# Four convolution layers as one composed 9-tap kernel per sample, in an adaLN-attention-FFN kernel on one core

### What does this kernel compute?

```python
TYPES = ('same', 'upsample', 'same', 'downsample')   # K = 3 taps, 32 -> 32 channels
def _layer(x, style, w, b, mw, mb, typ):
    s = style @ mw.T + mb
    weight = SCALE * w * s[:, None, :, None]
    demod = rsqrt(sum(weight * weight, axis=(2, 3)) + EPS)
    weight = weight * demod[:, :, None, None]            # one weight per sample
    if typ == 'same':         out = conv(x, weight) + b
    elif typ == 'upsample':   out = blur(conv_transpose(x, weight, stride 2) + b, 2 * BLUR_K)
    elif typ == 'downsample': out = conv(blur(x, BLUR_K), weight, stride 2) + b
    return out
...
h = chain(x, cond)                       # four _layer calls, no nonlinearity between them
y = x + attention(h) @ w_out.T + b_out
out = y + ffn(chain2(y, cond))           # ffn: kernel, bias, lora_A/B picked by gate, shared lora
```

### Which lines change?

The weights of the four layers are composed on the chip, from the last layer to the first, into one kernel of nine taps per sample (four output phases x 32 channels wide). For a quarter of the samples (8 at a time) the steps are PX (demodulation of layer 4), CP, CQ, CR (through layers 3, 2, 1), each a TensorE product and a VectorE scaling; the taps go to DRAM and come back as a band matrix `wc`. L4 then is the only layer on the data: three products a sample on the shifted input. A small direct chain EA to ED runs the four layers on seven positions at the ends and middle of each sample and gives the first row, the last row and the constant of all other rows, which `tokens_out` adds from a table. The high halves of the tokens move from VectorE to ScalarE, and the residual is kept phase by phase.

```diff
-        order = of(0, "PA.0 PB.0 L1.0 PC.0 L2.0 L2.1 L1.2 L3.0 L2.2 L2.3 L4.0 L4.1 L3.2") + of(1, "PA.0")
-        order += of(0, "L1.4 QK.0 V.0 V.1 L4.2 L2.4 L4.3 L2.5 SC.0 L1.6 L3.4 L2.6 SC.1")
...
+        order = of(0, "PA.0 PB.0 PX.0 CP.0 CQ.0 CR.0 EA.0 EB.0 EC.0 ED.0") + of(1, "PA.0 PB.0")
+        order += of(0, "PX.1 CP.1 CQ.1 CR.1 L4.0 L4.1 QK.0 V.0 V.1 PX.2 L4.2 L4.3 CP.2 SC.0 CQ.2 SC.1 CR.2")
+        order += of(0, "QK.2 PV.0 V.2 OUT.0 L4.4 SC.2 PV.1 V.3 L4.5 OUT.1 PX.3 SC.3 CP.3")
+        order += of(0, "QK.4 CQ.3 PV.2 V.4 CR.3 OUT.2 SC.4 PV.3 V.5 L4.6 L4.7 OUT.3 SC.5")
+        order += of(0, "QK.6 PV.4 V.6 OUT.4 SC.6 PV.5") + of(1, "PX.0") + of(0, "V.7") + of(1, "CP.0") + of(0, "OUT.5")
+        order += of(1, "CQ.0") + of(0, "SC.7 PV.6") + of(1, "CR.0 EA.0") + of(0, "OUT.6") + of(1, "EB.0")
+        order += of(0, "PV.7") + of(1, "EC.0") + of(0, "OUT.7")
+        order += of(1, "ED.0 PX.1 L4.0 L4.1 CP.1 LORA.0 CQ.1 LORA.1 CR.1 LORA.2 PX.2 LORA.3 L4.2 L4.3 CP.2 AX.0 Y.0 CQ.2 EA.1 "
+                       "Y.1 EB.1 CR.2 AX.2 PX.3 EC.1 Y.2 CP.3 ED.1 Y.3 CQ.3 CR.3 L4.4 L4.5 AX.4 Y.4 Y.5 L4.6 L4.7 AX.6 "
+                       "Y.6 Y.7")
@@ SyncE: the taps by way of DRAM, and the table of end rows @@
+            def store_taps(c, h):
+                sp.wait_ge(qc_ready, quarter(c, h))
+                sp.dma_start(taps_d[c, h, 0:8].rearrange("(t j) i n -> (j i) t n", t=2),
+                             qc[:, 0:2].rearrange("p t b o -> p t (b o)")).then_inc(q_out, 16)
+                sp.dma_start(taps_d[c, h, 8], qc[0:32, 2].rearrange("p b o -> p (b o)")).then_inc(q_out, 16)
+            def load_taps(c, h):
...
+                    done(sp, ("L4", c, 2 * h - 1) if h else ("L4", 0, G - 1))
+                sp.wait_ge(q_out, 32 * quarter(c, h))
+                for p in range(PH):
+                    sp.dma_start(wc[32 * p:32 * p + 32, p:p + QT, :],
+                                 taps_d[c, h, 0:QT].rearrange("j i n -> i j n")).then_inc(wc_in, 16)
...
+                for row, e in ((0, 0), (127, 2)):
+                    sp.dma_start(table[row:row + 1, g % 2].rearrange("p b s o -> p b (s o)"), ends[e:e + 1]
+                                 ).then_inc(tab_in[g % 2], 16)
+                sp.dma_start(table[1:127, g % 2].rearrange("p b s o -> p b (s o)"),
+                             ends[1].partition_broadcast(126)).then_inc(tab_in[g % 2], 16)
@@ TensorE: composition, one layer on the data @@
+            def demod_rows(step, c, h):
...
+                mm(a[:, 0:QW], scale32, d4diag[:, :, :], start=True, stop=True).then_inc(acc_ready, 1)
+            def taps_up3(step, c, h):
...
+                for i in range(2):
+                    last = mm(a[:, QW * i:QW * i + QW], c3[i], p4[:, i], start=True, stop=True)
+            def taps_up2(step, c, h):
...
+                for o in range(2):
+                    for i in range(2):
+                        last = mm(a[:, QW * o:QW * o + QW], cu[:, i, o].rearrange("p a b -> p (a b)"), p3[:, i],
+                                  start=i == 0, stop=i == 1)
+            def taps_up1(step, c, h):
...
+                mm(a[:, 0:QW], c1_b0, p2[:, 1], start=True, stop=True)
+                mm(a[:, QW:2 * QW], c1_a1, p2[:, 0], start=True, stop=False)
+                mm(a[:, QW:2 * QW], c1_b1, p2[:, 1], start=False, stop=True)
+                mm(b[0:32, 0:QW], c1_a2, p2[:, 0], start=True, stop=True).then_inc(acc_ready, 2)
-            def layer4(step, c, g):
+            def layers(step, c, g):
...
+                pe.wait_ge(wc_in, 64 * quarter(c, g // 2))
                 for b in range(GB):
                     o = a[:, 128 * b:128 * b + 128]
-                    for i, z in enumerate((z3[:, 0, g % 2, b, 1:1 + M], z3[:, 1, g % 2, b, 1:1 + M], halo[:, g % 2, b, :])):
-                        last = mm(o, z, t4[:, i].rearrange("p a b -> p (a b)"), start=i == 0, stop=i == 2)
+                    at = C * (GB * (g % 2) + b)
+                    for i in range(3):
+                        last = mm(o, z[:, b, i:i + 128], wc[:, 8 - 4 * i:12 - 4 * i, at:at + C], start=i == 0, stop=i == 2)
@@ VectorE: scalings of the composition, tokens, order of the work @@
+            def last_taps(step, c, h):
...
+                tt(xq[:, :, :], a[:, 0:QW].rearrange("p (b o) -> p b o", b=QB), per_batch(tabA[:, c, 2], c, h, (128, QB, C), 0, 1),
+                   ALU.mult).then_inc(xq_ready, 1)
...
+                tt(p4[:, :, :, :], tt4[:, :, :].unsqueeze(2).broadcast_to((128, 2, QB, C)),
+                   xq[:, :, :].unsqueeze(1).broadcast_to((128, 2, QB, C)), ALU.mult).then_inc(p4_ready, 1)
+            def scaled_taps(step, c, h, dst, layer, ready):
+                a = filled(dve, step)
+                tt(dst[:, :, :, :], a.rearrange("p (t b o) -> p t b o", t=2, b=QB),
+                   per_batch(tabA[:, c, layer], c, h, (128, 2, QB, C), 1, 1), ALU.mult).then_inc(ready, 1)
+            def tokens_out(step, c, g):
+                a = filled(dve, step)
+                dve.wait_ge(tab_in[g % 2], 48 * (4 * c + g // 2 + 1))
+                for b in range(GB):
+                    last = stt(cT[:, g % HG, :, C * b:C * b + C], a[:, 128 * b:128 * b + 128].rearrange("p (s o) -> p s o", s=PH),
+                               const[:, C_ROW:C_ROW + 1], table[:, g % 2, b], ALU.mult, ALU.add)
+                last.then_inc(ct_ready, 1)
...
                 elif kind == "PB":
                     tables(step, c)
+                    if c == 0:
+                        diagonal(0, 0)
+                        tap_sums(0, 2)
+                    else:
+                        diagonal(0, 1)
+                        split_weights(0)
+                        split_weights(1)
@@ ScalarE @@
-                    if g == 6:
+                    if g == 7:
                         act.wait_ge(lora_in, 16 * 7)
...
+                elif kind == "L4" and c == 0:
+                    act.wait_ge(ct_ready, nth(0, g))
+                    copy(cH[:, g % HG], cT[:, g % HG]).then_inc(ch_ready, 1)
```

More of the change, by code:

```diff
@@ L28 @@
 M = L // PH
-MP = M + 2
+XW = M + 2
 G, GB = 8, 4
 HG = G // 2
+NQ, QB = 4, 8
+QW = QB * C
 NL = 4
 TILE_B = (5, 4, 7, 6)
+SLOTS, QT = 12, 9
+EC, EW = 7, 9
 HEADS, HD = 32, 16
@@ L48 @@
 C_SEL = C_MASK + 8
[L49 to L57, removed]
+C_ROW = C_SEL + C
+C_SCALE = C_ROW + 8
+N_CONST = C_SCALE + 8
+W_T, W_UP = 0, TAPS * NL * C
+W_T1 = W_UP + TAPS * C
+W_T3, W_T3B = W_T1 + PH * C, W_T1 + 2 * PH * C
+W_C3 = W_T3B + PH * C
+W_C1 = W_C3 + 2 * PH * C
+W_B4 = W_C1 + 3 * PH * C + C
+N_W = W_B4 + C
+S_T, S_MB = NL * PH * C, NL * PH * C + B
+S_W = S_MB + NL
+S_CB = S_W + TAPS * NL * C
+N_S = S_CB + NL
 def shape_constants():
@@ L70, in shape_constants @@
     out[:, C_SEL:C_SEL + C] = np.tile(np.eye(C), (4, 1))
+    out[1:127, C_ROW] = 1.0
+    out[:, C_SCALE:] = SCALE
     return out
@@ L294, in build @@
         assert len(exp_after) == len(norm_after) == len(turn_after) == G
+        split_after = {max(order.index(("L4", 1, g)), order.index(("Y", 1, g - 2)) if g >= 2 else 0): g for g in range(G)}
+        assert len(split_after) == G
         def bank(step, i=0):
@@ L310, in filled, with done, quarter, half @@
             return bank(step, i)
+        def done(eng, step):
+            eng.wait_ge(acc_ready, first_use[step] + banks_of[step[0]])
         def nth(c, g):
             return 8 * c + g + 1
[L316 to L338, removed]
+        def quarter(c, h):
+            return NQ * c + h + 1
+        def half(c, k):
+            return c + k + 1
+        def half_size(c):
+            return B if c == 0 else B // 2
         def readers(step):
@@ L345, in readers @@
                 "PB": lambda: [(var_read, c + 1)],
[L346 to L349, removed]
+                "PX": lambda: [(xq_ready, quarter(c, g))],
+                "CP": lambda: [(p3_ready, quarter(c, g))],
+                "CQ": lambda: [(p2_ready, quarter(c, g))],
+                "CR": lambda: [(qc_ready, quarter(c, g))] * 2,
+                "EA": lambda: [(z1e_ready, half(c, g))],
+                "EB": lambda: [(z2e_ready, half(c, g))] * 2,
+                "EC": lambda: [(z3e_ready, half(c, g))] * 2,
+                "ED": lambda: [(eout_ready, half(c, g))],
                 "L4": lambda: [(ct_ready, nth(c, g))],
@@ L398, in _ @@
+            for g in range(G):
+                first_input(g)
+            sp.dma_start(chs[1][:, :], chain_s[1]).then_inc(chs_in[1], 16)
             sp.dma_start(bqk[:, :], bqk_d).then_inc(wide_in, 16)
@@ new lines, in _ @@
+            for h in range(1, NQ):
+                load_taps(0, h)
+                for g in (2 * h, 2 * h + 1):
+                    load_table(0, g)
+                for g in (2 * h - 2, 2 * h - 1):
+                    residual_input(g)
+                if h + 1 < NQ:
+                    store_taps(0, h + 1)
+            residual_input(6)
+            residual_input(7)
+            done(sp, ("CR", 0, NQ - 1))
+            sp.wait_ge(t2_ready, 12)
```

(224 more changed lines are left out.)

775 lines of the change are left out of this document (369 added, 406 removed).

### What does the profiler show before the change?

The page is one execution under the profiler, slowest core; times in us unless marked ns, Lnnn a source line. Parts: engine busy times, 40 slices in busy tenths (PEclk is TensorE's granted clock), DMA queues, the critical chain, the costliest instruction groups (busy, mean ns, idle before and its releaser), DMA issues.

```text
span 378.6 us, 6181 instructions
## 1 busy us (share of the span) xinstructions
PE 346.8 (92%) x2400; PEld 225.7 (60%) x2400; DVE 294.9 (78%) x504; ACT 141.3 (37%) x322; POOL 133.7 (35%) x153
## 2 busy tenths in 40 slices
PE   4999879999999999998697698999989999999996
PEld 3234629873696748967496235338479854375673
DVE  4778997168786999599999999999997735567461
ACT  1337570156953018300103025877440063550500
POOL 5322672808019630478005607232364000033000
PEclk9879998999999999999899699999999999999999
DMA  7838210000000001000300001028110011000001
GB/s 223 336 108 301 89 45 13 0 2 0 2 2 0 30 0 58 2 2 2 104 28 2 1 28 57 0 64 321 70 57 29 2 56 57 1 28 29 28 29 55
DMA packets 15581, 21.39 MB, mean 56 GB/s; under 512 B 2112, under 2 KB 10304, under 8 KB 15040
## 3 DMA queue, kind: packets, MB, share of 16 engines
q1 hardware_dynamic: 15264, 17.39, 13.7%
q10 hardware_dynamic: 288, 3.61, 2.4%
HBM read 16.79 MB, written 4.19 MB: 55 GB/s over the span
## 4 chain that ended last, share of the span: by engine, by line
PE 54%; DVE 31%; ACT 5%; DMA 4%; issue 3%; POOL 1%; SPq 1%; POOLq 0%; ACTq 0%; DVEq 0%
PE acc L576 18%; PE acc L541 6%; PE acc L495 6%; DVE pblk L1133 5%; PE acc L557 3%; PE acc L476 3%; DMA lbT<-in_lora_bT 3%; PE acc L479 2%; ACT z1b L710 2%; DVE S L1120 2%; PE acc L608 2%; PE acc L659 2%; PE acc L509 2%; DVE taps L968 2%; PE acc L635 2%
## 5 line engine op out<-in xcount | busy, mean ns | idle before, releaser
L816 POOL TENSOR_TENSOR km<-kT,const 128x1024 f32<-128x1024 f32 x32 | 63.0, 1970 | 77.3 <-DVE kT L1092 59.4
L710 ACT ACTIVATE z<-acc,tabB,tabA 128x128 f32<-128x128 f32 x176 | 64.8, 459 | 45.0 <-PE acc L495 23.1
L1133 DVE STREAM_TRANSPOSE pblk<-S 32x512 f32<-32x512 f32 x64 | 45.0, 703 | 1.2
L860 POOL TENSOR_TENSOR z<-z,edge 32x4 f32<-32x4 f32 x16 | 5.2, 324 | 110.3 <-DVE z L1048 56.3
L710 ACT ACTIVATE z1b<-acc,tabB,tabA 128x128 f32<-128x128 f32 x64 | 23.3, 476 | 54.7 <-PE acc L479 54.7
L576 PE MATMUL acc<-cH,wH 128*128 128x256 f32 x128 | 38.0, 297 | 5.8 <-DVE cL L1070 5.8
L541 PE MATMUL acc<-t,z 128*128 128x128 f32 x256 | 39.2, 276 | 0.1
L576 PE MATMUL acc<-cH,wL 128*128 128x256 f32 x128 | 37.6, 294 | 0.0
L576 PE MATMUL acc<-cL,wH 128*128 128x256 f32 x128 | 37.5, 293 | 0.0
L635 PE MATMUL acc<-woT,oT 128*128 128x512 f32 x64 | 31.9, 645 | 6.1 <-ACT oT L774 6.1
L541 PEld LDWEIGHTS acc<-t,z 128*128 128x128 f32 x256 | 34.3, 192 | 4.0 <-issue 3.6
(11 more groups left out here) (144 smaller groups left out, 727.4 us busy)
## 6 DMA issues: line engine op xcount, KB each, us to landing
wqkvT<-in_w_qkvT ACTq DMA_DIRECT2D x1, 3072.0 KB, 10.1
xp<-in_xph SPq DMA_DIRECT2D x8, 256.0 KB, 4.6
xres<-in_x SPq DMA_DIRECT2D x8, 256.0 KB, 4.9
scratch<-xs SPq DMA_DIRECT2D x8, 256.0 KB, 2.0
xp<-scratch SPq DMA_DIRECT2D x32, 64.0 KB, 2.1
out<-xs SPq DMA_DIRECT2D x8, 256.0 KB, 2.0
woT<-in_w_outT SPq DMA_DIRECT2D x1, 1024.0 KB, 7.4
kff<-in_ffn_w SPq DMA_DIRECT2D x1, 1024.0 KB, 4.9
```

Of the source, the lines that this page charges most:

```text
L710: last = nc.scalar.activation(dst[:, b, pad:pad + M], a[:, M * b:M * b + M], ACT.Identity, bias=tabB[:, layer, at:at + 1], scale=tabA[:, l ...
L816: tt(km[:, t], kT[:, t, g % 2, :].unsqueeze(1).broadcast_to((128, 8, 128)), mask, ALU.mult).then_inc(km_ready[t], 1)
L1133: last = v.transpose(pblk[q, r2, :, 32 * b:32 * b + 32], S[q, g % 2, 512 * r2:512 * r2 + 512].rearrange("p (h k) -> p h k", k=C))
```

### What were the times without the change?

| | median of the runs 380.63 us | span of the profile 378.6 us |
|---|---|---|
| TensorE (PE) busy | | 346.8 us, 92%, 2400 matmuls |
| VectorE (DVE) busy | | 294.9 us, 78%, 504 instructions |
| ScalarE (ACT) busy | | 141.3 us, 37%, 322 |
| GpSimd (POOL) busy | | 133.7 us, 35%, 153 |
| chain of waits | | PE 54%, DVE 31%, ACT 5%, DMA 4%, issue 3% |

### Faster or slower?

Run time went up by 13.7%.

The changed kernel took 433.52 us in the median of four runs (431.13 to 438.73); the kernel before took 380.16 us beside it. The ratio is 1.137, with a 95% interval of 1.128 to 1.146: 53 us slower. The profiled execution has a span of 429.6 us.

The account below looks back on a forecast made before the run. The prediction took TensorE to bound the kernel where the change acts: 380.6 - 37 (layers) + 15 (later start) = 359, less about 15 (VectorE's stage, ScalarE copy), plus about 7 (new waits): 351 us, range 333 to 369.

Parts of the forecast that it names:

- 38 us of products for eight compositions: On TensorE, eleven products 256 wide per quarter of 8 samples, 4.7 us a quarter, times eight quarters: 38 us added.
- 11 us for the end chains: On TensorE, the end chains' added work, by the prediction's own estimate about 11 us.
- 15 for a later start: At the start, the first attention product comes at 71 us instead of 56.37, 15 later, behind compositions, tap store and load.
- 7 for all later waits: After the start, new waits of the second chain's turns and tap loads add about 7 us.
- TensorE's work that left was set equal to time won: Net about 52 us of TensorE work leaves; after the first attention product about 72 us of layers remain for 109, 37 less.
- The 15 us counted for VectorE's stage and for a ScalarE copy: VectorE-limited stage, and a ScalarE copy no longer waiting for lora weights ahead of the last output: about 15 us less.
- the mechanism of the other side: Serial compositions at both chains' starts, late taps and tables: 50 us of waiting, ending near 390 us; slower given 0.10.
- VectorE's relief: VectorE, limiting 180 to 220 us, loses layer scaling and shift copies, gains some four evictions near 0.69 us per quarter.

### Why was the prediction wrong?

The main cause of the 53 us: the steps that the change adds cost 93 us, and the layers that it takes away gave back 41. The composed kernel replaces layers on the data, with which TensorE was busy for 93% of the attention stage, by short chains in which every step waits for the step before it: of the 93 us, 42 are waits between TensorE and VectorE and the taps' way by DRAM, which make no product, 29 the end chains with their table, and 21.5 the products and scalings of six compositions. Put back piece by piece, from a kernel that has only the one layer on the data and one composition per chain:

| kernel | us | added |
|---|---|---|
| one layer on the data, one composition per chain, no end rows | 338.8 | |
| + the end chains and their table | 368.0 | 29.1 |
| + TensorE's products of the other six compositions, without waits | 388.0 | 20.0 |
| + VectorE's scalings of these, without waits | 389.5 | 1.5 |
| + the waits between the two, and the stores of the taps | 418.1 | 28.7 |
| + reading the band back for each quarter (the change, median of three runs) | 431.4 | 13.3 |
| the kernel before | 380.2 | |

The kernel before took 380.1 us beside four of these kernels and 381.3 beside the two without waits, so 20.0 and 28.7 are uncertain by about 1 us. Another order of putting back could share the sum out otherwise.

Two steps of the prediction failed. The first is its price of the new steps. It counted some 38 us of products for eight compositions, 11 us for the end chains, and for latency 22 us: 15 for a later start and 7 for all later waits. The products cost less than it said (20.0 us for six of the eight, where its price makes 28). The latency cost more: the turns between TensorE and VectorE with the stores measured 28.7 us and the reading back of the band 13.3, 42 us where 22 stood. The end chains cost 29.1 us where 11 stood; TensorE was busy with them for 23.2 us (289.3 - 266.0; some 6 us of it the lower clock, by the estimate below), and they are four turns in a row, at the start (the first attention product comes 15.7 us later with them, 73.1 against 57.4 us) and again in the tail (15.1 us).

The second, and the larger, is that TensorE's work that left was set equal to time won, up to the work that had been done before the first attention product. Of 80.8 us of TensorE's busy time that left in the kernel with the one layer alone, 41.3 became time. By the forecast's own prices that kernel would have taken some 290 us (351 without the 22, the 11 and the 28 for six compositions); it took 338.8, and these 49 us are more than half of the 80 between forecast and measurement. The attention stage, 228.9 us before, did not go below 197.7 us whatever was left out. What holds it there was not tried, so this cause stays open: its chain of waits shows VectorE's softmax and transposes and GpSimd's masked keys by turns with TensorE. The 15 us counted for VectorE's stage and for a ScalarE copy were not tried alone either.

Two things that the estimate lacked stand in the trace of the first attention product, which was put at 71 us and came at 84.8. VectorE's tables for the second chain met a long GpSimd subtraction: two operations of 0.23 and 0.29 us took 3.3 and 3.5 us, 6.3 us more in all. And TensorE, idle between the turns, was granted less clock, in these stretches of 20 us (columns as in the stages above):

```profile
20.00:40.00 20.00, 14.00 (x47) 7.88 (x46) 6.42 (x15) 0.00 (x0) 10.52 (x26) 0.89 0.45 138
40.00:60.00 20.00, 6.62 (x34) 5.62 (x26) 13.93 (x26) 3.06 (x3) 6.89 (x2) 0.50 0.19 43
60.00:80.00 20.00, 12.62 (x54) 9.03 (x55) 9.96 (x15) 0.00 (x0) 0.00 (x0) 0.67 0.07 19
```

At the granted clock of 0.50, the lower of its two levels, a step of eight matmul records took 3.75 us where it takes 1.92 in the tail. The Trainium skill, in TensorE: Matmul & The Clock Gate, Part 1: The HAM clock gate, has the idle array at 1.2 GHz and the busy one at 2.4; the trace agrees, with 0.50 in a stretch in which TensorE was busy for 6.6 of 20 us, and 1.00 in the tail of the kernel before, busy for 95%. In the first composition, from 20 to 34 us, the same step took 3.77 us although the trace gives a granted clock of 1.00 there; that is not explained.

Over the whole span the mean granted clock fell from 0.973 to 0.879. Read in slices of 2 us, TensorE's busy time multiplied by the clock that was missing (one minus the granted share) sums to 32 us, against 9 in the kernel before: as an estimate, the lower clock lengthened TensorE's work by some 23 us, not all of it on the path. Between the kernels without the waits and with them it makes some 5 (25 against 30 us) of the 28.7. So the lower clock comes with the waits and adds to them, but is not the whole loss.

A cure by order alone was tried: with the second quarter's composition put behind the first attention product, that product started at 73.3 us, but the kernel took 442.0 us; the next groups then waited for their band (23.7 us in all, 12.4 in the change) and tokens (17.1, where it was 6.8).

What was right: the mechanism of the other side, which the prediction gave 10%, serial compositions at both chains' starts and taps that arrive late group by group. It was priced at 390 us, some 40 short, and it still took the work that left for time won. VectorE's relief was real (51 us less work); what it won by itself was not measured.

### What carries over to other kernels?

When work is replaced by less work, count the steps that wait for one another and give each its full turn, from the rows: product, eviction, and for a way by DRAM store, issue and load (10 us here, from 205.4 us, when the store was on its way, to 215.5 us, when the last part of the band had landed). Then ask for each stage what independent work runs beside that relay; only a part of the removed work may come back as time, as here 41 of 81 us. A chain on few columns can still be dear: four direct layers on seven positions per sample cost 29 us with their table, where 11 had been counted.

### What did the runs show of the hardware?

VectorE beside GpSimd. The same two operations of `tables` (VectorE's scale tables) in the changed kernel, first for chain 0 while GpSimd had nothing to do, then for chain 1 while GpSimd ran L1052 twice (a subtraction of two SBUF tiles, 3.44 us each):

```profile
16.93 0.23 DVE L1152 TENSOR_SCALAR dv<-dv 128x128 f32<-128x128 f32 x1
17.19 0.29 DVE L1153 TENSOR_TENSOR dd<-dv 128x128 f32<-128x128 f32 x1
...
51.80 3.33 DVE L1152 TENSOR_SCALAR dv<-dv 128x128 f32<-128x128 f32 x1
55.17 3.53 DVE L1153 TENSOR_TENSOR dd<-dv 128x128 f32<-128x128 f32 x1
```

```profile
51.58 6.97 POOL L1052 TENSOR_TENSOR wL<-wqkvT,wH 128x1536 fp32r<-128x1536 f32 x2 [19.88 <-ACT wH L876]
```

Each of VectorE's operations ended within 0.2 us of one of GpSimd's (51.58 + 3.44 = 55.02 and 58.55 us). In the kernel with the one layer alone, where these tables came at 38.5 us, they took the same 3.33 and 3.53 us beside the same subtraction. A sum of the second end chain (`z3e`, L1238) took 4.22 us, where the same line took 0.63 for twice the columns at the start; it ended 0.25 us after a GpSimd subtraction of 4.61 us (`laL`), and the chain's last product waited for it. That GpSimd held VectorE up is read from these times; no run moved the subtraction away. The Trainium skill, GPSIMD Engine Reference, 1. Specifications, says that GpSimd's SBUF interfaces are shared with VectorE, and names contention with instructions in a two-port mode or with two SBUF inputs; the trace agrees for L1153 and `z3e`, which read two SBUF tiles. L1152 reads one, and no row shows whether it ran in a two-port mode. By these times an operation of 0.3 us took as long as the GpSimd instruction beside it.

The way by DRAM. A 256 KB store of taps landed in 2.2 us (median), and the 288 KB loads of the band, issued four together, in 5.2 us (median; 3.3 to 7.3). Stores of end rows took 1.5 us for 48 KB and 1.4 for 24 KB: at these sizes the time hardly changes with the bytes.
